# Tower kernel, first gated expert stage: turned combine weights go to DRAM once and come back spread over the partitions for experts 3 to 15; experts 0 to 2 keep the spreading product

## The chip, the cores and the metric

One Trainium2 chip. One program runs on all 8 cores at once, each core with its own input; no core waits for another. The metric is the device time of the slowest core in microseconds. The time before is the median of three runs.

## What is computed

The reference is a tower of four levels on x of shape (2, 64, 128, 64): a tokenizer, and then attention and feed-forward branches in turn. The change lies in the feed-forward branch of the first level, a mixture of 16 gated experts of which each token uses its best two:

```python
def _L0_ffn_ref(x, gate_w, gate_b, w1, w2, w3):
    logits = jnp.einsum('bsd,de->bse', x, gate_w) + gate_b
    probs = jax.nn.softmax(logits, axis=-1)
    top_probs, top_idx = jax.lax.top_k(probs, 2)
    top_probs = top_probs / jnp.sum(top_probs, axis=-1, keepdims=True)
    dispatch = jnp.sum(jax.nn.one_hot(top_idx, n_experts, dtype=x.dtype) * top_probs[..., None], axis=-2)
    h1 = jnp.einsum('bsd,edh->bseh', x, w1)
    h2 = jnp.einsum('bsd,edh->bseh', x, w2)
    hidden = jax.nn.silu(h1) * h2
    expert_out = jnp.einsum('bseh,eho->bseo', hidden, w3)
    return jnp.einsum('bseo,bse->bso', expert_out, dispatch)

h = _L0_tok_ref(x, L0_tok_W)
h = h + _L0_attn_ref(_layernorm(h, axis=-1), L0_attn_W)
h = h + _L0_ffn_ref(_layernorm(h, axis=-1), L0_ffn_gate_w, L0_ffn_gate_b, L0_ffn_w1, L0_ffn_w2, L0_ffn_w3)
```

The model width is 64, an expert's hidden width 128. All arrays are float32.

## The kernel before

Each core holds 1024 tokens of 64 features in SBUF, as 8 tiles of 128 tokens. The stages follow each other as blocks; between two blocks all five engines meet. Constants: P = 128, D = 64, BANK = 512 columns of one PSUM bank, G = 2 halves, TPG = 4 tiles in a half, E0 = 16 experts.

Turned for the products, the tokens lie in `xt`: 128 partitions (64 features of the even tiles above, 64 of the odd tiles below) by 512 columns. So an up product for all tokens is a pair of 64-row products, one for each half of the partitions, into two banks.

**The router** (`Router`, paired) runs inside the normalising stage ahead of the experts. VectorE chooses two experts for each token and makes the weights of the chosen in small steps, each of which releases the next through one counter (`choose`). The last three are L1378, the sum of the two choices (`rt_both`), L1383, its value rounded to the short float format float32r in which TensorE is quicker (the high part), and L1388, what the rounding left (the low part). Both parts stand beside each other in `rt_pair` (`cp`), in 32 columns each. TensorE turns `cp` (L1239, four transposes, after step LAST = 11), and the result is copied to `ct`: one half by VectorE (L1392), one by ScalarE (L1268). On TensorE the first up products of experts 0 to 3 (L1441) run beside the router, and ScalarE activates them (L1467) ahead of its copy. In `ct` partition 64 r + e holds the weights of expert e for the tokens of tile parity r (high part), and partition 64 r + 32 + e the low part. GpSimd clears `cp` and writes the selectors `sel128` (L1276), 2 x 64 columns of ones and zeros for each of 16 experts.

**The expert stage** (`swiglu_experts_stage`) has a loop over experts on each engine, in an order written out by hand:

- TensorE: a spread (L1670), selector of expert e + 2 times `ct`, which puts the expert's weights on all partitions of one PSUM bank; the plain up products of expert e + 4 (L1441 with `xt`); the weighted up products of expert e + 1 (L1441 with `x_xs`); the down products of expert e (L1686), which add up in bank 6.
- ScalarE: silu of the plain up products, into one of six buffers (L1467).
- VectorE: the hidden product of expert e, silu times the weighted up products (L1721), then the weighting of the tokens for expert e + 2, `xt` times the spread weights (L1711, into one of two buffers).
- SyncE: loads for later stages: `mid` and `late` in two halves each (L1654), then the bias strips of the next level's attention (L1655). GpSimd waits for `mid` and `late` before it takes up the root of the next normalisation.

At the end ScalarE copies the sum, TensorE turns it back (L1694), and VectorE adds it to h (L1733). The order on VectorE, whose waits the change touches, is:

```python
weight_tokens(0)
weight_tokens(1)
for e in range(E0):
    dve.wait_ge(silu.sem, silu(e + 1))
    dve.wait_ge(up2.sem, up2(e + 1))
    if e >= 2:
        dve.wait_ge(down.sem, down(e - 1))
    nc.vector.tensor_tensor(hid...)
    if e + 2 < E0:
        weight_tokens(e + 2)
```

Of the kernel before, what the change touches and what calls it, by code (L numbers as in the profile page):

```python
# [28 lines left out]
P = 128  # L29
# [1092 lines left out]
class Router:  # L1122
# [5 lines left out]
    def __init__(self, tw, experts, gate, bias, second_softmax, selectors, ups, next_func, hidden=None, own=False,  # L1128
# [14 lines left out]
        self.LAST = 14 if second_softmax else 11  # L1143
# [126 lines left out]
    def clear(self, pool):  # L1270
# [3 lines left out]
        if self.paired:  # L1274
            pool.memset(self.cp[:, :, :, :, :], 0.0).then_inc(self.cleared.sem, 1)
            pool.tensor_scalar(self.selectors[:, :, :], wide(self.tw.w("pair_rows"), D), 1.0, 1.0, ALU.mult, ALU.mult)  # L1276
        else:
            pool.memset(self.cp[:, :, :, :], 0.0).then_inc(self.cleared.sem, 1)
            pool.tensor_scalar(self.selectors[:, :, :], wide(self.tw.w("expert_rows")[:, 0:self.E], self.selectors.shape[2]),
                               1.0, 1.0, ALU.mult, ALU.mult)  # L1280

    def choose(self, dve):
# [92 lines left out]
        for b in range(self.halves):  # L1375

            wait_step(b, hits + 2)
            done(b, nc.vector.tensor_tensor(both[:, half(b)], c2[:, half(b), 0], c2[:, half(b), 1], ALU.add))  # L1378
        for b in range(self.halves):
# [4 lines left out]
        for b in range(self.halves):  # L1384
# [9 lines left out]
    def passed(self):  # L1394
# [5 lines left out]
        if self.hidden:  # L1400
            self.hidden_made.passed(G)
            self.hidden_kept.passed(G)

# [227 lines left out]
def swiglu_experts_stage(tw, h, ups, later, strips, following):  # L1631
# [11 lines left out]
    FINAL = (7, 0)  # L1643
    with ExitStack() as ctx:
        hid = tw.sb("x0_hid", [P, 2, 2 * BANK], ctx=ctx)
# [4 lines left out]
        def _(sp):  # L1650

            for raw, src in later:
# [11 lines left out]
        def _(pe):  # L1664
# [12 lines left out]
            for e in range(E0):  # L1677
                if e + 2 < E0:
# [25 lines left out]
        def _(dve):  # L1704
            def weight_tokens(e):


                dve.wait_ge(spread.sem, spread(e + 1))
                if e >= 2:
                    dve.wait_ge(up2.sem, up2(e - 1))  # L1710
                nc.vector.tensor_tensor(xs[:, e % 2, :], tw.xt[:, :], ps[:, SPREAD, :], ALU.mult).then_inc(scaled.sem, 1)  # L1711
# [14 lines left out]
            for b in range(G):  # L1726
# [5 lines left out]
                rows = h[:, TPG * b:TPG * b + TPG, :]  # L1732
                nc.vector.tensor_tensor(rows, rows, ps[:, FINAL[b], 0:TPG * D].rearrange("p (k d) -> p k d", d=D),  # L1733
                                        ALU.add).then_inc(y_added.sem, 1)
    for s in (up, up2, spread, silu, scaled, hid_ready, down):
        s.passed(E0)
    for s in (y_copied, y_ready, y_added):
# [842 lines left out]
def vit_tower_kernel(nc, x, wk, early, mid, late, full, row, toeplitz, qk, out):  # L2580

    with ExitStack() as ctx:
# [9 lines left out]
        tw.late = tw.sb("late", [P, tw.late_lay.n])  # L2592
        tw.early_landed, tw.full_landed, tw.row_landed, tw.later_landed, tw.strips_landed, tw.out_landed = (
# [31 lines left out]
        with ExitStack() as l0:  # L2625
# [11 lines left out]
            tw.ct = tw.sb("ct0", [P, BANK], F32R, ctx=l0)  # L2637
            tw.sel128 = tw.sb("sel128", [P, E0 * 2, D], F32R, ctx=l0)
# [264 lines left out]
```

## Time and profile before

| what | before |
|---|---|
| median of 3 runs | 405.63 us (405.03 to 405.75) |
| the profiled execution, its own time | 406.43 us |
| its slowest core (core 0), span | 404.7 us |
| spans of the eight cores | 394.2 to 404.7 us |
| TensorE busy in that span | 343.9 us (85%) |
| VectorE, ScalarE, GpSimd busy | 208.5, 164.5, 53.6 us |
| read from memory, written to it | 14.13 MB, 0.07 MB |

The profile is of the slowest core. Times in it are microseconds from that core's first instruction. A row of the timeline gives start, duration, engine, source line, operation, what is written and read, the count of instructions that were merged, and in brackets how long the engine had been idle and what ended it. A float product stands as two records, a product of rounded operands as one; matmul records overlap, so the distance from start to start is what a product takes of TensorE's time, not the duration of its record.

### The profile page before, as it was taken

To read this page: it belongs to the slowest core of one execution; us is meant where nothing else is said; L and a number is where in the kernel's file an instruction comes from. 1 tells how busy PE (TensorE), PEld (TensorE's weight loads), DVE (VectorE), ACT (ScalarE), POOL (GpSimd) and SP (SyncE) were. 2 spreads that over 40 slices of the span, in tenths; PEclk is the share of its full clock that TensorE was granted. 3 is DMA by queue.
4 is the path that set the end of the run, shared out by engine and by line. 5 is a ranking of instruction groups with operands and counts; after the bars stand their busy time and mean duration, and the time that the engine had idled before them with its cause. 6 is when DMAs were issued, how large, how long until landed. Compare 5 with 4: busy or idle time off the path is not lost. (4 is left out here: it accounts for less than half of the span.)

```text
span 404.7 us, 5457 instructions; the slowest of 8 cores (394.2 to 404.7 us)
## 1 busy us (share of the span) xinstructions
PE 343.9 (85%) x2005; PEld 196.8 (49%) x2005; DVE 208.5 (52%) x602; ACT 164.5 (41%) x305; POOL 53.6 (13%) x77
## 2 busy tenths in 40 slices
PE   4577998899996899589789898988789689999966
PEld 3343565333323456343576665656543455555633
DVE  1035736755565662755552656656352468666241
ACT  1014733333320695150344656465553048555121
POOL 0020005000002020410511121212300200000210
PEclk9998999999998999999657999999999899999985
DMA  8992000495000000010000000000000000000000
GB/s 157 219 264 84 0 2 2 110 306 209 0 0 1 2 0 2 12 41 2 0 2 1 0 2 0 2 0 2 2 1 0 0 2 1 2 0 2 0 2 6
DMA packets 4326, 14.54 MB, mean 36 GB/s; under 512 B 846, under 2 KB 3278, under 8 KB 3788
## 3 DMA queue, kind: packets, MB, share of 16 engines
q1 hardware_dynamic: 4300, 14.20, 13.3%
q8 instruction: 16, 0.26, 0.3%
q14 instruction: 10, 0.08, 0.1%
HBM read 14.13 MB, written 0.07 MB: 35 GB/s over the span
## 5 line engine op out<-in xcount | busy, mean ns | idle before, releaser
L236 PE MATMUL ps<-idle 128*128 128x512 f32 x135 | 48.1, 489 | 15.2 <-PEq L615 5.3
L431 POOL TENSOR_TENSOR ln_rstd<-ln_widened,minus_half 128x4 f32<-128x4 f32 (+1 forms) x31 | 31.9, 1038 | 205.3 <-DVE ln_widened L424 205.3
L236 PEld LDWEIGHTS ps<-idle 128*128 128x128 f32 x135 | 28.8, 229 | 23.9 <-issue 17.6
L663 PEld LDWEIGHTS ps<-w_full,a_prob 128*128 128x128 f32 x256 | 28.2, 143 | 22.7 <-issue 13.1
L757 DVE TENSOR_REDUCE a_raw_max<-ps 128x1 f32<-128x1024 f32 x24 | 29.4, 1224 | 16.7 <-PE ps L648 16.3
L663 PE MATMUL ps<-w_full,a_prob 128*128 128x128 f32 x256 | 35.6, 283 | 1.0 <-ACT a_prob L722 0.3
L681 PE MATMUL ps<-a_prob_t,xn 128*64 128x256 f32 x256 | 32.9, 388 | 0.2 <-issue 0.2
L648 PE MATMUL ps<-xt,a_q 64*128 64x512 f32 x96 | 27.5, 654 | 3.1 <-ACT a_prob L722 3.0
L711 ACT COPY a_prob_t<-ps 128x512 f32<-128x512 f32 x32 | 18.9, 591 | 25.3 <-PE ps L663 25.3
L722 ACT ACTIVATE a_prob<-ps,a_nmax 128x1024 f32<-128x1024 f32 x24 | 26.9, 1120 | 4.7 <-DVE a_nmax L760 4.6
L1467 ACT ACTIVATE x_silus<-ps 128x1024 f32<-128x1024 f32 x16 | 16.1, 1022 | 30.0 <-PE ps L1441 30.0
L1721 DVE TENSOR_TENSOR x_hid<-x_silus,ps 128x1024 f32<-128x1024 f32 x16 | 19.5, 1221 | 16.4 <-PE ps L1441 15.1
L681 PEld LDWEIGHTS ps<-a_prob_t,xn 128*64 128x64 f32 x256 | 16.4, 136 | 9.9 <-issue 3.5
L770 DVE COPY a_prob_t<-ps 128x512 f32<-128x512 f32 x24 | 16.4, 684 | 4.3 <-PE ps L663 4.3
L1441 PE MATMUL ps<-xt,early 64*128 64x512 f32 x64 | 17.6, 636 | 0.5 <-ACT x_silus L1467 0.5
L1686 PE MATMUL ps<-x_hid,w_full 128*64 128x512 f32 x64 | 17.3, 618 | 0.4 <-DVE x_hid L1721 0.4
L1441 PE MATMUL ps<-x_xs,early 64*128 64x512 f32 x64 | 16.9, 605 | 0.0
L819 POOL TENSOR_TENSOR h<-h,a_y 128x128 f32<-128x128 f32 x12 | 5.5, 457 | 74.8 <-DVE a_y L800 74.3
L321 PE MATMUL ps<-series,taps 128*64 128x256 f32 x64 | 10.0, 487 | 5.4 <-DMA series<-in_x 5.4
L1851 DVE TENSOR_TENSOR xp_hid<-xp_a,ps 128x1024 f32<-128x1024 f32 x7 | 8.5, 1220 | 9.7 <-PE ps L1772 9.6
L1711 DVE TENSOR_TENSOR x_xs<-xt,ps 128x512 f32<-128x512 f32 x16 | 11.0, 688 | 4.0 <-PE ps L1670 4.0
L648 PEld LDWEIGHTS ps<-xt,a_q 64*128 64x128 f32 x96 | 7.6, 190 | 10.9 <-issue 5.4
(248 smaller groups left out, 555.8 us busy)
## 6 DMA issues: line engine op xcount, KB each, us to landing
bias_strips<-in_toeplitz SPq DMA_DIRECT2D x1, 4096.0 KB, 20.3
w_full<-in_full SPq DMA_DIRECT2D x1, 2109.0 KB, 23.3
early<-in_early SPq DMA_DIRECT2D x2, 1028.0 KB, 16.4
mid<-in_mid SPq DMA_DIRECT2D x2, 866.0 KB, 9.3
series<-in_x SPq DMA_DIRECT2D x2, 576.0 KB, 9.6
series<-in_x SPq DMA_DIRECT2D x2, 448.0 KB, 12.8
qk_rows<-in_qk SPq DMA_DIRECT2D x1, 512.0 KB, 3.6
wk_rows<-in_wk SPq DMA_DIRECT2D x1, 370.1 KB
```

The costliest lines, as they stand in the source:

```text
L236: self.nc.tensor.matmul(self.ps[:, bank, :], self.idle[:, 0:P], self.idle[:, :], start=True, stop=True)
L431: pool.tensor_tensor(self.rstd[:, t], self.widened[:, t], self.tw.minus_half[:, t], ALU.pow)\
L648: mm = nc.tensor.matmul(ps[:, S_BANK + 2 * (i % 2) + r, :], query(g, j, nt)[row], keys[row, :], start=True, stop=True)
L663: mm = nc.tensor.transpose(ps[:, T_BANK + half, k * P:(k + 1) * P], prob[:, u % 2, (4 * half + k) * P:(4 * half + k + 1) * P], tw.w("ident"))
L681: mm = nc.tensor.matmul(ps[64 * j:64 * j + 64, O_BANK + g % 2, 0:Q], value(members[j], 2 * (w % 4) + w // 4), prob_t[:, g % 2, j, w, :], s ...
L711: nc.scalar.copy(prob_t[:, g % 2, j, 4:8, nt * P:(nt + 1) * P], ps[:, T_BANK + 1, :].rearrange("p (a b) -> p a b", a=4)).then_inc(pt_secon ...
L722: nc.scalar.activation(prob[:, i % 2, :], source, ACT.Exp, bias=nmax[:, i:i + 1], scale=scale, accum_out=total[:, g, nt, j:j + 1]).then_in ...
L757: nc.vector.tensor_reduce(raw_max[:, i:i + 1], source, AX.X, ALU.max, negate=True)\
L770: nc.vector.tensor_copy(prob_t[:, g % 2, j, 0:4, nt * P:(nt + 1) * P], ps[:, T_BANK, :].rearrange("p (a b) -> p a b", a=4)).then_inc(pt_fi ...
L1441: mm = nc.tensor.matmul(tw.ps[:, bank + r, :], tw.early[row, first:first + H0], tokens[row, :], start=True, stop=True)
L1686: mm = nc.tensor.matmul(ps[D * r:D * r + D, Y, :], tw.w("l0_w3")[:, e * D:(e + 1) * D], hid[:, e % 2, r * BANK:(r + 1) * BANK], start=(e = ...
L1721: nc.vector.tensor_tensor(hid[:, e % 2, :], silus[:, e % ups.buffers, :], tw_banks(tw, ups.second_bank(e)), ALU.mult)\
```

## The change

The router makes only the plain float sum and writes it straight to the high columns of `cp` (the low columns stay zero), so LAST is 9. `ct` and the selectors become plain float, and the selectors are written for three experts only. In the expert stage SyncE first writes `ct` to the DRAM tensor `spread_rows` (128 x 512), waits until that has landed, and issues 26 loads: for each expert from 3 to 15 and each half of the partitions one row of `spread_rows`, repeated for 64 partitions of `x_rows`. The loads of `mid`, `late` and the strips follow behind them. TensorE spreads for experts 0, 1 and 2 only. VectorE's weighting of experts 3 to 15 waits for the two loads of that expert and reads `x_rows` in SBUF. The sum, the copies and the number of up and down products stay.

```diff
--- before.py
+++ after.py
@@ -1140,7 +1140,7 @@
         self.GAP = 3
         self.TURN = 5
         self.SHARE = 8
-        self.LAST = 14 if second_softmax else 11
+        self.LAST = 14 if second_softmax else 9 if paired else 11
     def after(self, step, b):
@@ -1273,7 +1273,8 @@
         pool.memset(self.lg[:, :, :], -3.0e38).then_inc(self.cleared.sem, 1)
         if self.paired:
             pool.memset(self.cp[:, :, :, :, :], 0.0).then_inc(self.cleared.sem, 1)
-            pool.tensor_scalar(self.selectors[:, :, :], wide(self.tw.w("pair_rows"), D), 1.0, 1.0, ALU.mult, ALU.mult)
+            pool.tensor_scalar(self.selectors[:, :, :], wide(self.tw.w("pair_rows")[:, 0:self.selectors.shape[1]], D),
+                               1.0, 1.0, ALU.mult, ALU.mult)
         else:
             pool.memset(self.cp[:, :, :, :], 0.0).then_inc(self.cleared.sem, 1)
             pool.tensor_scalar(self.selectors[:, :, :], wide(self.tw.w("expert_rows")[:, 0:self.E], self.selectors.shape[2]),
@@ -1375,13 +1376,17 @@
         for b in range(self.halves):
             wait_step(b, hits + 2)
-            done(b, nc.vector.tensor_tensor(both[:, half(b)], c2[:, half(b), 0], c2[:, half(b), 1], ALU.add))
-        for b in range(self.halves):
+            if self.paired:
+                done(b, nc.vector.tensor_tensor(self.parts(b, 0)[0], self.by_pair(c2[:, half(b), 0]),
+                                                self.by_pair(c2[:, half(b), 1]), ALU.add))
+            else:
+                done(b, nc.vector.tensor_tensor(both[:, half(b)], c2[:, half(b), 0], c2[:, half(b), 1], ALU.add))
+        for b in range(0 if self.paired else self.halves):
             wait_step(b, hits + 3)
             high, whole = self.parts(b, 0)
             done(b, nc.vector.tensor_copy(high.bitcast(F32R), whole))
-        for b in range(self.halves):
+        for b in range(0 if self.paired else self.halves):
             wait_step(b, hits + 4)
             (low, whole), high = self.parts(b, 1), self.parts(b, 0)[0]
@@ -1402,6 +1407,9 @@
             self.hidden_kept.passed(G)
+BY_PRODUCT = 3
 class SwigluUps:
@@ -1641,7 +1649,10 @@
     y_copied, y_ready, y_added = (tw.counter(x) for x in ("x_ycopied", "x_yready", "x_yadded"))
     Y, SPREAD = 6, 7
     FINAL = (7, 0)
+    weights_out = nc.alloc_semaphore("x0_weights_out")
+    spread_landed = {e: nc.alloc_semaphore(f"x0_landed{e}") for e in range(BY_PRODUCT, E0)}
     with ExitStack() as ctx:
+        rows = tw.sb("x0_rows", [P, E0 - BY_PRODUCT, BANK], ctx=ctx)
         hid = tw.sb("x0_hid", [P, 2, 2 * BANK], ctx=ctx)
         yt = tw.sb("x0_yt", [P, BANK], ctx=ctx)
         block = ctx.enter_context(nc.Block())
@@ -1649,6 +1660,14 @@
         @block.sync
         def _(sp):
+            sp.dma_start(tw.spread_rows, tw.ct[:, :]).then_inc(weights_out, 16)
+            sp.wait_ge(weights_out, 16)
+            for e in range(BY_PRODUCT, E0):
+                for r in range(2):
+                    sp.dma_start(rows[D * r:D * r + D, e - BY_PRODUCT, :],
+                                 tw.spread_rows[D * r + e:D * r + e + 1, :].to_broadcast([D, BANK]))\
+                        .then_inc(spread_landed[e], 16)
             for raw, src in later:
                 for half in range(2):
                     sp.dma_start(raw[64 * half:64 * half + 64, :], src).then_inc(tw.later_landed, 16)
@@ -1675,7 +1694,7 @@
             spread_over_rows(1)
             ups.weighted_products(pe, 0)
             for e in range(E0):
-                if e + 2 < E0:
+                if e + 2 < BY_PRODUCT:
                     spread_over_rows(e + 2)
                 if ups.ahead < e + ups.ahead < E0:
                     ups.products(pe, e + ups.ahead)
@@ -1705,10 +1724,16 @@
             def weight_tokens(e):
-                dve.wait_ge(spread.sem, spread(e + 1))
                 if e >= 2:
                     dve.wait_ge(up2.sem, up2(e - 1))
-                nc.vector.tensor_tensor(xs[:, e % 2, :], tw.xt[:, :], ps[:, SPREAD, :], ALU.mult).then_inc(scaled.sem, 1)
+                if e < BY_PRODUCT:
+                    dve.wait_ge(spread.sem, spread(e + 1))
+                    weights = ps[:, SPREAD, :]
+                else:
+                    dve.wait_ge(spread_landed[e], 32)
+                    weights = rows[:, e - BY_PRODUCT, :]
+                nc.vector.tensor_tensor(xs[:, e % 2, :], tw.xt[:, :], weights, ALU.mult).then_inc(scaled.sem, 1)
             weight_tokens(0)
             weight_tokens(1)
@@ -1729,11 +1754,12 @@
                     dve.wait_ge(y_added.sem, y_added(1))
                     following.begin(dve, h)
                 dve.wait_ge(y_ready.sem, y_ready(b + 1))
-                rows = h[:, TPG * b:TPG * b + TPG, :]
-                nc.vector.tensor_tensor(rows, rows, ps[:, FINAL[b], 0:TPG * D].rearrange("p (k d) -> p k d", d=D),
+                tokens = h[:, TPG * b:TPG * b + TPG, :]
+                nc.vector.tensor_tensor(tokens, tokens, ps[:, FINAL[b], 0:TPG * D].rearrange("p (k d) -> p k d", d=D),
                                         ALU.add).then_inc(y_added.sem, 1)
-    for s in (up, up2, spread, silu, scaled, hid_ready, down):
+    for s in (up, up2, silu, scaled, hid_ready, down):
         s.passed(E0)
+    spread.passed(BY_PRODUCT)
     for s in (y_copied, y_ready, y_added):
         s.passed(G)
@@ -2590,6 +2616,7 @@
         tw.minus_half = tw.sb("minus_half", [P, NT])
         tw.mid = tw.sb("mid", [P, tw.mid_lay.n])
         tw.late = tw.sb("late", [P, tw.late_lay.n])
+        tw.spread_rows = nc.dram_tensor("spread_rows", (P, BANK), F32).ap()
         tw.early_landed, tw.full_landed, tw.row_landed, tw.later_landed, tw.strips_landed, tw.out_landed = (
             nc.alloc_semaphore(name) for name in ("early_landed", "full_landed", "row_landed", "later_landed",
                                                   "strips_landed", "out_landed"))
@@ -2634,8 +2661,8 @@
                                 lambda g, j: h[:, QT * (2 * g + j):QT * (2 * g + j + 1), :],
                                 beside=lambda pool: await_weights(tw, pool), following=norm_r0, warm=6,
                                 opening=QueryOpening(tw, qt, early_part("l0_attn")))
-            tw.ct = tw.sb("ct0", [P, BANK], F32R, ctx=l0)
-            tw.sel128 = tw.sb("sel128", [P, E0 * 2, D], F32R, ctx=l0)
+            tw.ct = tw.sb("ct0", [P, BANK], ctx=l0)
+            tw.sel128 = tw.sb("sel128", [P, BY_PRODUCT * 2, D], ctx=l0)
             ups = SwigluUps(tw, l0)
             norm_stage(tw, h, router=Router(tw, E0, early_part("l0_gate"), tw.r("l0_gate_b"), False,
                                             tw.sel128, ups, ACT.Silu, paired=True), norm=norm_r0)
```

TensorE, from the start of the expert block; the rows of before (`sel` is the selector, `ct` the turned weights, `early` the weights of the up products, `x_xs` the weighted tokens):

```order
L1663 UNCONDITIONAL_BRANCH
L1670 MATMUL ps<-ct,sel 128x512
L1441 MATMUL ps<-xt,early 128x512 x2
L1670 MATMUL ps<-ct,sel 128x512
L1441 MATMUL ps<-x_xs,early 128x512 x2
L1670 MATMUL ps<-ct,sel 128x512
L1441 MATMUL ps<-x_xs,early 128x512 x2
L1686 MATMUL ps<-x_hid,w_full 64x512 x2
L1670 MATMUL ps<-ct,sel 128x512
L1441 MATMUL ps<-xt,early 128x512 x2
L1441 MATMUL ps<-x_xs,early 128x512 x2
L1686 MATMUL ps<-x_hid,w_full 64x512 x2
```

The same place on TensorE in the changed kernel:

```order
L1682 UNCONDITIONAL_BRANCH
L1689 MATMUL ps<-ct,sel 128x512
L1449 MATMUL ps<-xt,early 128x512 x2
L1689 MATMUL ps<-ct,sel 128x512
L1449 MATMUL ps<-x_xs,early 128x512 x2
L1689 MATMUL ps<-ct,sel 128x512
L1449 MATMUL ps<-x_xs,early 128x512 x2
L1705 MATMUL ps<-x_hid,w_full 64x512 x2
L1449 MATMUL ps<-xt,early 128x512 x2
L1449 MATMUL ps<-x_xs,early 128x512 x2
L1705 MATMUL ps<-x_hid,w_full 64x512 x2
```

From the fourth spread on, that of expert 3, the spreads are gone: plain pair, weighted pair and down products follow each other directly.

SyncE in the expert block, changed kernel (before, the block had only the last three of these rows, L1654 and L1655 there):

```order
L1660 UNCONDITIONAL_BRANCH [waits barrier_Pool_Activation_PE_DVE_SP_release]
L1664 DMA spread_rows<-ct 128x512
L1668 DMA x_rows<-spread_rows 64x512 [waits x0_weights_out]
L1668 DMA x_rows<-spread_rows 64x512 x25
L1673 DMA mid<-in_mid 64x3464 x2
L1673 DMA late<-in_late 64x644 x2
L1674 DMA bias_strips<-in_toeplitz 128x8192
```

The three rows of loads for later stages now stand behind one write, one wait and 26 loads.

VectorE in the expert block, changed kernel, with its waits:

```order
L1736 TENSOR_TENSOR x_xs<-xt,ps 128x512 [waits x0_spread] x2
L1746 TENSOR_TENSOR x_hid<-x_silus,ps 128x1024 [waits x0_up2,x0_silu]
L1736 TENSOR_TENSOR x_xs<-xt,ps 128x512 [waits x0_spread,x0_up2]
L1746 TENSOR_TENSOR x_hid<-x_silus,ps 128x1024 [waits x0_up2,x0_silu]
L1736 TENSOR_TENSOR x_xs<-xt,x_rows 128x512 [waits x0_landed3,x0_up2]
L1746 TENSOR_TENSOR x_hid<-x_silus,ps 128x1024 [waits x0_down,x0_up2,x0_silu]
```

The order is that of before; what the weighting of expert 3 waits for is now a landing, and the hidden product of expert 2 stands behind it.

## Rows read from the trace of the kernel before

**Rows 1.** The page's first line: the slowest core's span and the range.
```profile
span 404.7 us, 5457 instructions; the slowest of 8 cores (394.2 to 404.7 us)
```

**Rows 2.** Stretches: length, busy time (count) of each engine, granted clock, DMA share, GB/s.
```profile
core 0: us, PE busy (x) PEld busy (x) DVE busy (x) ACT busy (x) POOL busy (x), PEclk, DMA share, GB/s
83.00:117.00 34.00, 34.00 (x133) 10.91 (x131) 19.49 (x21) 10.24 (x10) 0.00 (x0) 1.00 0.39 140
...
core 0: us, PE busy (x), PEclk, DMA share, GB/s
...
182.00:230.00 48.00, 41.34 (x232) 0.79 0.00 1
...
core 2: us, PE busy (x), PEclk, DMA share, GB/s
...
182.00:230.00 48.00, 39.41 (x290) 1.00 0.00 1
```

**Rows 3.** Timeline of one expert in the middle of the stage.
```profile
95.44 1.08 PE L1686 MATMUL ps<-x_hid,w_full 128*64 128x512 f32 x4
95.61 1.22 DVE L1721 TENSOR_TENSOR x_hid<-x_silus,ps 128x1024 f32<-128x1024 f32 x1 [1.29 <-PE ps L1441]
96.45 0.50 PE L1670 MATMUL ps<-ct,sel 128*128 128x512 f32 x1
96.88 1.13 PE L1441 MATMUL ps<-xt,early 64*128 64x512 f32 x4
96.99 0.69 DVE L1711 TENSOR_TENSOR x_xs<-xt,ps 128x512 f32<-128x512 f32 x1 [0.15 <-PE ps L1670]
98.06 1.02 ACT L1467 ACTIVATE x_silus<-ps 128x1024 f32<-128x1024 f32 x1 [2.33 <-PE ps L1441]
98.80 1.08 PE L1686 MATMUL ps<-x_hid,w_full 128*64 128x512 f32 x4
```

**Rows 4.** Timeline of TensorE at the end of the stage.
```profile
120.60 1.08 PE L1686 MATMUL ps<-x_hid,w_full 128*64 128x512 f32 x4
121.61 1.13 PE L1441 MATMUL ps<-x_xs,early 64*128 64x512 f32 x4
122.67 1.08 PE L1686 MATMUL ps<-x_hid,w_full 128*64 128x512 f32 x4
```

**Rows 5.** Timeline of TensorE: nine rounded products; two full float products of another stage.
```profile
64.18 2.31 PE L236 MATMUL ps<-idle 128*128 128x512 f32 x9 [0.48 <-PEq L615]
...
305.05 1.88 PE L1551 MATMUL ps<-xp_a,w_full 128*128 128x512 f32 x4
```

**Rows 6.** Timeline: end of the router and start of the stage.
```profile
71.71 1.94 ACT L1467 ACTIVATE x_silus<-ps 128x1024 f32<-128x1024 f32 x2 [0.31 <-PE ps L1441]
71.97 0.31 DVE L1383 CAST rt_pair<-rt_both 128x64 fp32r<-128x64 f32 x2
72.20 0.35 DVE L1388 TENSOR_TENSOR rt_pair<-rt_both,rt_pair 128x64 f32<-128x64 f32 x2
72.51 0.66 PE L1239 MATMUL ps<-w_full,rt_pair 128*128 128x128 f32 x4
73.54 0.37 ACT L1268 CAST ct<-ps 128x256 fp32r<-128x256 f32 x1
74.20 0.47 PE L1670 MATMUL ps<-ct,sel 128*128 128x512 f32 x1 [1.04 <-PEq L502]
```

**Rows 7.** Issues on SyncE's queue (timeline), then issues with KB each and us to landing.
```profile
74.16 1.11 SPq L1654 DMA_DIRECT2D mid<-in_mid  x2
75.32 1.80 SPq L1654 DMA_DIRECT2D late<-in_late  x2
...
bias_strips<-in_toeplitz SPq DMA_DIRECT2D x1, 4096.0 KB, 20.3
...
qk_rows<-in_qk SPq DMA_DIRECT2D x1, 512.0 KB, 3.6
...
out_h<-h SPq DMA_DIRECT2D x1, 64.0 KB, 1.6
```

**Rows 8.** A stretch in which loads to 64 partitions run (columns as rows 2).
```profile
76.00:78.00 2.00, 2.00 (x8) 0.79 (x9) 1.35 (x2) 0.81 (x1) 0.00 (x0) 1.00 0.92 226
```

**Rows 9.** First use of what is loaded: GpSimd's root (timeline), VectorE's reads of the strips.
```profile
127.44 1.06 POOL L431 TENSOR_TENSOR ln_rstd<-ln_widened,minus_half 128x4 f32<-128x4 f32 x1 [58.79 <-DVE ln_widened L424]
...
L747 DVE CUSTOM_DVE_ANT_0 a_logits<-ps,bias_strips x8: 1224/1225/1226, 137.7 to 152.2; 128x1024 f32<-128x1024 f32 x8
```

## The prediction

> **What bounds the kernel now.** I read the first line of the page and the table of stretches by core first, then the timeline of one expert, then the two ends of the expert stage, and last the DMA issues. The slowest core spans 404.7 us [rows 1]. The change lies in the sixteen-expert stage, which TensorE begins at 74.20. There the granted clock is 1.00 and TensorE is busy 34.00 of 34.00 us, with VectorE at 19.49 and ScalarE at 10.24 [rows 2]. So this stage ends when TensorE has issued its products, and a product taken off TensorE is time off the span, as long as no new wait comes.
>
> One expert shows it [rows 3]. The down products of one expert start at 95.44 and of the next at 98.80: 3.36 us. In between lie down products 1.01 (95.44 to 96.45), one spread 0.43 (96.45 to 96.88) and two pairs of up products 1.92 (96.88 to 98.80, so 0.96 each). VectorE needs 1.22 for the hidden product and 0.69 for the weighted tokens, 1.91 of the 3.36; ScalarE needs 1.02. At the end of the stage, where no spread and no plain up pair is left, down to weighted pair is again 1.01 (120.60 to 121.61), and a lone pair before a down takes 1.06 (121.61 to 122.67) [rows 4]. The 1.01 before a pair is the same with and without a spread between, so removing a spread saves its full 0.43 and no cost of switching comes back.
>
> **The change part by part.**
>
> *Thirteen spreads go.* Each has the form of the row at 96.45 and takes 0.43 from start to next start [rows 3]: 13 x 0.43 = 5.6 us, all on TensorE's gapless path. The period becomes 2.93 us for eleven experts, and 2.07 (1.06 + 1.01) for the two late experts whose period was 2.50. VectorE's 1.91 stays under both. For a pair, ScalarE starts its activation 1.18 after the pair starts (96.88 to 98.06) and takes 1.02; the next pair of that kind now comes 2.93 after, so 0.7 is left. The hidden product must be done before the down products one period later; it starts about 1.2 after its pair and takes 1.22, and these down products come at least 3.13 after (1.06 + 1.01 + 1.06), so 0.7 is left here too, in the short periods.
>
> *Three spreads turn from the rounded to the full float product.* Both operands of L1670 are now plain float. A full 128x512 product of 128 rows stands as two records: two products take 1.88, hence about 0.9 each; nine rounded ones take 2.31, 0.24 to 0.26 each [rows 5]. The added cost is 0.66 each, 2.0 us for three. Low end: 0.43 each, if the 0.43 in place simply doubles (1.3 in all). High end: the whole 0.9 each, 2.7. I take 2.0, since it is a difference of two like rows. These lie on the path too: TensorE goes without a pause from one to the next.
>
> *The weighted tokens read SBUF and not PSUM for thirteen experts.* Same form, 128x512; I keep 0.69. If it became half as long or half as long again, VectorE's load would be 1.6 to 2.3 of 2.93: no change of the sum.
>
> *Two router steps go* (L1383, L1388). The turn product needs the last, which ends at 72.55; but TensorE is itself busy with up products until then, and the stage begins only when ScalarE has copied its half of the turned weights at 73.54, after four activations that end at 73.65 and don't depend on these steps [rows 6]. I take 0; bounds are 0 and the steps' own 0.6 gained. Their absence is hidden by those activations. The selector on GpSimd shrinks from 2048 to 384 columns; nobody waits for it.
>
> *The new chain of transfers.* SyncE writes the turned weights (256 KB), waits, and issues 26 loads of 128 KB. An issue costs 0.55 by the row at 74.16 (two in 1.11), and 0.9 by the next (two in 1.80). Landing from issue took 1.6 us for 64 KB to memory and 3.6 for 512 KB [rows 7]; between them by size, 256 KB gives 2.5 and 128 KB 1.9. So the write is in at 74.2 + 2.5 = 76.7, the pair for expert 3 is issued by 77.8 and lands at about 79.7. With both ends unfavourable (3.6 for either, 0.9 an issue) it is 74.2 + 3.6 + 1.8 + 3.6 = 83.2. When is it needed? By the steps above, with three long spreads, down of expert 1 starts at 83.6, the weighted pair of expert 3 at 85.5 and down of expert 2 at 86.5. On VectorE the weighting of expert 3 stands ahead of the hidden product of expert 2 (1.22), so it must start by about 84.4. That is 4.7 us of cover, 1.2 at the bad end. Supply after that: two issues in 1.1 us, or 256 KB at the 226 GB/s of a stretch of loads to 64 partitions [rows 8], 1.2 us; use: 2.93 us per expert. The margin only grows.
>
> The Trainium skill, "DMA: Bandwidth & Descriptors", section "Anatomy of one DMA", puts a fixed cost of about 2.0 us plus bytes over 436 GB/s on one transfer (fitted on GpSimd's path). An estimate from it is 2.6 for the write and 2.3 for a load, which would move the first arrival from 79.7 to about 80.2 and leave the sum as it is.
>
> *What is queued behind.* The loads of mid, late and the bias strips move behind the 26. Before, the strips landed 20.3 after their issue, 23 us after the stage's start. Now they begin at about 76.7 + 26 x 0.58 = 92 (0.58: 128 KB at 226 GB/s) and land at about 115, mid and late at about 105. GpSimd waits for mid and late ahead of its root at 127.44, VectorE reads the strips first at 137.7 [rows 9]; less the 3.6 gained these are 123.8 and 134.1. Cover: 18 us each. Price 0; once it is gone, each us late is a us on the span.
>
> Sum: -5.6 + 2.0 = -3.6 us. The profiled execution took 406.43 (404.7 of span and 1.7 around it), so it would be 402.8; it stands 0.8 above the median of the runs, 405.63. Against that median: 402.0. By the bounds: -5.6 + 1.3 - 0.6 = -4.9 (400.7) and -5.6 + 2.7 = -2.9 (402.7).
>
> **The rivals.**
>
> *A. The transfers go one after another, and the stage becomes bound by them (slower).* If each 128 KB load must have landed before the next moves, an expert costs 2 x 1.9 = 3.8 us, more than the 2.93 it is used in. Expert 3 lands at 80.5, expert 15 at 80.5 + 12 x 3.8 = 126.1; it is needed at 84.4 + 10 x 2.93 + 2 x 2.07 = 117.8. That is 8.3 us of wait; mid and late, issued behind, land at about 137 where GpSimd would want them at 132: 5 more. Together -3.6 + 8.3 + 5 = +10: 415. It decides from (117.8 - 80.5)/12 = 3.1 us per expert. Against it: the two loads of mid were issued 0.5 apart and their DMA engines ran at 226 GB/s at once [rows 7, 8]. For it: no row shows many small loads back to back after a write. The Trainium skill, same page, "Rules for kernel authors", says that two transfers to disjoint halves of the partitions serialize as they share the same engines, and that transfers under 64 KB mostly pay overhead; the trace agrees on the first as far as bandwidth goes, 226 GB/s there [rows 8], and a fixed cost paid in series would be this rival.
>
> *B. The first rows come late, once.* Something unseen in the write and read of the same memory adds 5 to 8 us: then weighting of expert 3 stalls by up to 3.6, TensorE behind it, and the later experts are in time. Result 402.3 to 405.6. Against: the landings above.
>
> *C. The clock falls elsewhere.* In 182 to 230 core 0 had 0.79 granted and core 2 had 1.00 [rows 2], and they span 404.7 and 394.2 [rows 1]. Everything after the stage comes 3.6 us earlier, so the low stretches of the slowest core may fall on more or less work. One more stretch of 8 us at 0.79 is worth 8 x 0.21 = 1.7 us either way: 400.3 or 403.7; two of them against us give 405.4. For: the cores differ in just this. Against: the slowest of eight came out at 405.03 to 405.75 in three runs, so the eight average it out.
>
> *D. Something else holds TensorE in the shorter period, so that the removed spreads give nothing.* Then only the 2.0 remains: 406 to 407.6. Against: the two places with 0.7 us of room counted above.
>
> **How the numbers follow.** Forecast as summed 0.72, C 0.14, B 0.06, A 0.05, D 0.03. About 0.2% (0.8 us) is what a measurement of this kernel can tell from no change: same is 404.8 to 406.4. Faster: 0.72 + 0.12 of C + 0.04 of B = 0.88. Same: 0.02 of C, 0.02 of B, 0.01 of D = 0.05. Slower: A and the rest of D, 0.07. The range 400.0 to 404.4 holds the forecast with its bounds, most of C and half of B, some 0.85. The likeliest time is 402.0.
>
> **What the changed profile would show.** Spread rows: three, each with two matmul records, about 1.1 from start to the next pair. From down to down 2.93 us in the middle and 2.07 for the late experts; the stage's last down products start about 3.6 earlier relative to its first spread. Among the waits in the stage no VectorE wait on the loaded rows; if there is one on the first, B holds, if on the later ones with a period over 2.93, A. DMA busy in the stage to about 115, and no wait on GpSimd's root. The forecast is wrong if the period in the middle is over 3.0, if a spread costs over 1.4, or if the other stages differ by over 1.5 us.

## The result and the profile after

The changed kernel took 400.37 us (median of 4 runs, 399.76 to 402.28) beside 405.33 us before (404.56 to 405.75): ratio 0.9895, 95% interval 0.9853 to 0.9938, so 2.5 to 6.0 us less (4.3 by the ratio, 5.0 by the two medians). Medians are over all runs; the ratio and its interval leave out executions in which the cores of one half of the chip ran at a lower granted clock. The prediction was 402.0 in a range of 400.0 to 404.4. The profiled execution took 400.89 us with a slowest core of 399.1 (core 2), where before it was 406.43 and 404.7.

I call "the stage" the time from the first spread to the start of the last down product. Before it ran from 74.20 [rows 6] to 124.6 on core 0. The row of that line in the kernel before (count, shortest, middle and longest duration, first and last start, form), and one of the down products near its end:

```profile
L1686 PE MATMUL ps<-x_hid,w_full x64: 592/618/643, 78.6 to 124.6; 128*64 128x512 f32 x64
...
118.10 1.08 PE L1686 MATMUL ps<-x_hid,w_full 128*64 128x512 f32 x4
```

and the two lines of the changed kernel, core 2:

```profile
L1689 PE MATMUL ps<-ct,sel x6: 592/630/697, 72.9 to 77.6; 128*128 128x512 f32 x6
...
L1705 PE MATMUL ps<-x_hid,w_full x64: 592/618/643, 79.2 to 119.6; 128*64 128x512 f32 x64
```

So 50.4 us have become 46.7: 3.7 less. It is the same on all eight cores (50.4 on each before, 46.6 or 46.7 on each after), and it is the number by which the experiments below are read.

Timeline of TensorE and of the weighting, changed kernel, core 2: the first two spreads, two experts of the middle, and the end.

```profile
72.91 1.10 PE L1689 MATMUL ps<-ct,sel 128*128 128x512 f32 x2 [1.04 <-PEq L502]
73.94 1.13 PE L1449 MATMUL ps<-xt,early 64*128 64x512 f32 x4
75.00 1.13 PE L1689 MATMUL ps<-ct,sel 128*128 128x512 f32 x2
76.06 1.13 PE L1449 MATMUL ps<-x_xs,early 64*128 64x512 f32 x4
...
80.56 0.68 DVE L1736 TENSOR_TENSOR x_xs<-xt,x_rows 128x512 f32<-128x512 f32 x1
...
85.08 1.08 PE L1705 MATMUL ps<-x_hid,w_full 128*64 128x512 f32 x4
86.09 1.13 PE L1449 MATMUL ps<-xt,early 64*128 64x512 f32 x4
87.06 1.02 PE L1449 MATMUL ps<-x_xs,early 64*128 64x512 f32 x4
88.01 1.08 PE L1705 MATMUL ps<-x_hid,w_full 128*64 128x512 f32 x4
...
113.49 1.08 PE L1705 MATMUL ps<-x_hid,w_full 128*64 128x512 f32 x4
114.50 1.13 PE L1449 MATMUL ps<-x_xs,early 64*128 64x512 f32 x4
115.56 1.08 PE L1705 MATMUL ps<-x_hid,w_full 128*64 128x512 f32 x4
```

A spread now stands as two records and takes 1.03 to 1.06 to the next product, where it took 0.43 [rows 3]. From down to down it is 2.93 us (85.08 to 88.01) where it was 3.36, and 2.07 at the end (113.49 to 115.56) where it was 2.50 (118.10 to 120.60, the second in [rows 4]). Down to pair is still 1.01. The weighting of expert 3 reads `x_rows` and starts 7.65 us after the first spread without having waited.

The transfers of the same core, issues first, then KB each and microseconds to landing:

```profile
72.87 0.33 SPq L1664 DMA_DIRECT2D spread_rows<-ct  x1
75.56 16.44 SPq L1668 DMA_DIRECT2D x_rows<-spread_rows  x26
92.05 1.24 SPq L1673 DMA_DIRECT2D mid<-in_mid  x2
93.32 1.91 SPq L1673 DMA_DIRECT2D late<-in_late  x2
95.28 0.66 SPq L1674 DMA_DIRECT2D bias_strips<-in_toeplitz  x1
...
bias_strips<-in_toeplitz SPq DMA_DIRECT2D x1, 4096.0 KB, 22.0
x_rows<-spread_rows SPq DMA_DIRECT2D x26, 128.0 KB, 3.1
...
spread_rows<-ct SPq DMA_DIRECT2D x1, 256.0 KB, 2.7
```

The write landed in 2.7 us (forecast 2.5), an expert's two loads went out every 1.26 us (16.44 / 13; forecast 1.2), but a load took 3.1 us to land where I had 1.9. And not every core has it so well. On core 6 the middle landing was 5.7 us and VectorE did wait for the rows of expert 3 (the first spread; the waits of the stage; the weighting itself, start and duration):

```profile
70.42 1.10 PE L1689 MATMUL ps<-ct,sel 128*128 128x512 f32 x2 [1.04 <-PEq L502]
...
DVE x_xs L1736 <- DMA x_rows<-spread_rows: 2.3, 1, 2.3
...
80.42 0.69 DVE L1736 TENSOR_TENSOR x_xs<-xt,x_rows 128x512 f32<-128x512 f32 x1 [2.28 <-DMA x_rows<-spread_rows]
```

So this weighting began 10.0 us after the first spread. The prediction put the last harmless moment at 84.4 - 74.2 = 10.2. Core 7 was the same, and the stage of both is as long as that of the others: two of eight cores used the cover nearly to its end, and nothing was lost. GpSimd's root waited for VectorE, not for a landing, on all cores; core 2:

```profile
122.41 1.06 POOL L431 TENSOR_TENSOR ln_rstd<-ln_widened,minus_half 128x4 f32<-128x4 f32 x1 [56.43 <-DVE ln_widened L424]
```

Where do the 5.0 us come from, if the stage gives 3.7? On the two profiled slowest cores the difference is 5.6: 3.7 in the stage, 1.3 because the first spread comes at 72.9 and not at 74.2, 0.6 behind the stage. Nothing ties the last two to the change: the first spread came between 70.2 and 74.2 on the eight cores before (mean 71.9) and between 70.0 and 73.7 after (71.5), and what follows the stage took 272.7 to 282.6 before (mean 278.0) and 278.4 to 280.7 after (279.5). The slowest of eight is the worst sum of these two.

### The profile page after: what moved, and what is told of

The parts are those of the page before. It is cut to its first block and busy times, and to the rows that moved or that the text cites. A ratio compares the mean times of both kernels' runs of the same rounds, so it can differ in the third digit from the quotient of the medians.

```text
span 399.1 us, 5460 instructions; the slowest of 8 cores (396.2 to 399.1 us)
## 1 busy us (share of the span) xinstructions
PE 338.6 (85%) x1995; PEld 193.5 (48%) x1995; DVE 206.9 (52%) x598; ACT 164.5 (41%) x305; POOL 52.2 (13%) x77
## 5 line engine op out<-in xcount | busy, mean ns | idle before, releaser
L2264 ACT ACTIVATE xt<-ps,w_full 128x256 f32<-128x256 f32 x12 | 6.8, 563 | 13.6 <-PE ps L2359 13.3
```

## The experiments

Two theories stood at the start. Theory 1: the change is worth the stage's 3.7 us and nothing else. Theory 2: the earlier start of all that follows is worth another 1 to 1.5 us by where the clock falls. The rivals of the prediction were tried too, by making them happen.

**The changed kernel again**, unaltered, on two chips.

> The changed kernel unaltered, timed once more. Theory 1 (the whole gain is the 3.7 us that the expert stage is shorter, 46.7 against 50.4 us from the first spread to the last down product; the rest of the 5.0 us measured is the scatter of the start and of the clock): 401.6 us, 3.2 to 4.2 below before. Theory 2 (the earlier start of all that follows is worth another 1 to 1.5 us by where the clock falls): 400.4, 4.7 to 5.2 below before.

> The changed kernel once more, since the last chip scattered by some tens of us, and as the measure for the kernels sent with it. Theory 1 (stage's 3.7 us only): 3.2 to 4.2 us below before. Theory 2 (clock adds): 4.7 to 5.2 below. Stage 46.6 us on all cores for both.

On the first chip the runs scattered too far to read a time (before 404.8 to 450.2, changed 401.6 to 427.2). On the second: 400.67 us (12 runs) beside 405.12 before, ratio 0.9907, interval 0.9860 to 0.9954. That is 1.9 to 5.7 us less; the point is 3.8, and the two medians differ by 4.5, so the time of the slowest core lies between the theories and decides little. The mean span of all eight cores is steadier. Over the runs that the ratio uses it was 400.1 us before (8 runs, 397.6 to 401.9) and 396.5 changed (12 runs, 394.7 to 397.6): 3.6 less, 2.3 to 4.9 as a 95% interval. Stage 46.6 or 46.7 on all cores in both profiles. What followed the stage took 273.4 to 279.8 in one (mean 275.5) and 273.5 to 280.7 in the other (278.2), where it was 278.0 before and 279.5 in the first profile of the changed kernel. Theory 1 fits, and theory 2, which wanted 4.7 to 5.2, isn't needed; as an effect of some 1 us it isn't excluded.

**Idle products in place of the time gained.**

```diff
+                if e in (4, 5, 6, 7):
+                    tw.keep_warm(SPREAD, 4)
```

> The changed kernel with 16 idle products on TensorE inside the expert loop (four each in experts 4 to 7), 16 x 0.24 = 3.8 us, so that all that follows starts as late as before the change. Theory 1: the gain is the stage's alone, so the time is that of before within 0.6 us (405.0 to 406). Theory 2 (clock): before plus nothing too, but the changed kernel and this one differ by 5 us and not by 3.8. A third (the loads or the new DRAM tensor change something outside the stage): the time stays 1 to 1.5 us below before, at 404.

The sixteen idle products cost 4.5 us in place, 0.28 each, and not 3.8 (stage 51.2, which is 0.8 longer than before). The chip was the scattered one: the two quickest runs took 407.1 and 408.3, above all forecasts, and 0.8 of it is the longer stage. So the third outcome, a time below before, did not appear. Between theories 1 and 2 this run decides nothing.

**All experts by the float spread, no transfers.**

```diff
-BY_PRODUCT = 3
+BY_PRODUCT = 16
-            sp.dma_start(tw.spread_rows, tw.ct[:, :]).then_inc(weights_out, 16)
...
```

> All sixteen experts by the full float spread, no write and no loads (router and plain float as in the changed kernel). By the sum a full float spread costs 0.43 + 0.63 us in place: 16 x 0.63 = 10.1 us more than before, stage 60.5 us, time 415.5. Rival (the float spread overlaps its neighbours in the middle of the stage, so that it costs less there, 0.43 more as a doubling would be): 16 x 0.43 = 6.9, stage 57.3, time 412.

Stage 60.3 or 60.4 us on every core: 10.0 above before, 0.63 for each of sixteen. The quickest run took 414.6 (forecast 415.5). In the middle of the stage, core 4:

```profile
95.17 1.08 PE L1697 MATMUL ps<-x_hid,w_full 128*64 128x512 f32 x4
96.18 1.12 PE L1681 MATMUL ps<-ct,sel 128*128 128x512 f32 x2
97.24 1.13 PE L1449 MATMUL ps<-xt,early 64*128 64x512 f32 x4
98.20 1.02 PE L1449 MATMUL ps<-x_xs,early 64*128 64x512 f32 x4
99.15 1.08 PE L1697 MATMUL ps<-x_hid,w_full 128*64 128x512 f32 x4
```

The spread takes 1.06 and the period is 3.98, against 0.43 and 3.36. The doubling that I had as the low end is wrong, the difference of two like rows was right. It also says what the float format is worth alone: without the transfers this change would be a loss of 10 us.

**Rounded weights.** The turned weights and the selectors are in the rounded format; what the rounding loses is left out, in the three spreads and in the thirteen transferred rows alike.

```diff
...
-            tw.ct = tw.sb("ct0", [P, BANK], ctx=l0)
+            tw.ct = tw.sb("ct0", [P, BANK], F32R, ctx=l0)
-            tw.sel128 = tw.sb("sel128", [P, BY_PRODUCT * 2, D], ctx=l0)
+            tw.sel128 = tw.sb("sel128", [P, BY_PRODUCT * 2, D], F32R, ctx=l0)
```

> The changed kernel with turned weights and selectors in the rounded float format (the parts lost in rounding are left out), so that the three spreads are short again. By the sum: three spreads 0.63 shorter each, stage 46.7 - 1.9 = 44.8 us, and total 1.9 below the changed kernel, if the rows of expert 3 are in time 1.9 us earlier (the cover was 4.7 by the prediction, but on the cores whose first rows landed 6.5 us after issue it was used up, so there it predicts a wait of 1.5 to 2 us and no gain). Rival (no core is late): 1.9 on all eight cores.

Stage 44.7 or 44.8 on all eight cores, 1.9 less, as the sum has it. VectorE waited for the rows of expert 3 on seven cores, 0.2 to 1.3 us, and so used them 6.2 to 7.4 us after the first spread; no core lost anything. My fear for the slow cores did not come true in this profile: none had rows as late as cores 6 and 7 above. The total (first chip again) can't be read.

**The two router steps put back**, in plain float.

```diff
-        self.LAST = 14 if second_softmax else 9 if paired else 11
+        self.LAST = 14 if second_softmax else 11
...
-            done(b, nc.vector.tensor_copy(high.bitcast(F32R), whole))
+            done(b, nc.vector.tensor_copy(high if self.paired else high.bitcast(F32R), whole))
...
```

> The two router steps put back on VectorE (copies and differences in plain float), all else as changed. By the sum they are hidden by ScalarE's four activations: the distance from the last of these to the first spread stays (2.5 us from the start of the last pair of activations, 70.42, to the first spread, 72.91), stage 46.6, time the same. Rival: they were on the path, and the first spread comes 0.6 us later after that pair.

From the start of the last pair of activations to the first spread: before 71.71 to 74.20 [rows 6], changed 70.42 to 72.91 (2.49 both), with the steps back 70.17 to 72.67 (2.50), core 3, with a stage of 46.6 or 46.7 on all cores:

```profile
70.17 1.94 ACT L1472 ACTIVATE x_silus<-ps 128x1024 f32<-128x1024 f32 x2 [0.32 <-PE ps L1446]
...
70.66 0.36 DVE L1390 TENSOR_TENSOR rt_pair<-rt_both,rt_pair 128x64 f32<-128x64 f32 x2
70.97 0.66 PE L1239 MATMUL ps<-w_full,rt_pair 128*128 128x128 f32 x4
...
72.67 0.67 PE L1686 MATMUL ps<-ct,sel 128*128 128x512 f32 x1 [1.04 <-PEq L502]
```

The steps are worth nothing; the activations hide them.

**One expert's loads at a time**: rival A made on purpose.

```diff
                         .then_inc(spread_landed[e], 16)
+                sp.wait_ge(spread_landed[e], 32)
```

> SyncE waits after each expert's two loads until they have landed, which is rival A of the prediction made on purpose. An expert then costs two issues (1.2 us) and a landing alone (2.7 to 3.1): 3.3 to 3.7 us where it is used in 2.93. Expert 3's rows come 6.3 us after the first spread, expert 15's some 48 to 51, and are wanted 43.6 after it: 4 to 7 us of wait in the second half of the stage, stage 51 to 54; mid and late follow behind and GpSimd waits for them some 5 to 8 us more. Total 9 to 15 us above the changed kernel. Rival (the decision point of 3.1 us per expert is wrong, the cover lasts): stage 46.6.

Core 2, SyncE's queue, VectorE's wait, and GpSimd's root:

```profile
73.82 44.10 SPq L1668 DMA_DIRECT2D x_rows<-spread_rows  x26
120.30 1.11 SPq L1674 DMA_DIRECT2D mid<-in_mid  x2
...
DVE x_xs L1737 <- DMA x_rows<-spread_rows: 15.1, 10, 2.7
...
132.67 1.03 POOL L431 TENSOR_TENSOR ln_rstd<-ln_widened,minus_half 128x4 f32<-128x4 f32 x1 [68.50 <-DMA late<-in_late]
```

An expert costs (120.30 - 73.82) / 13 = 3.6 us here. VectorE waits ten times, and the stage is 53.0 us, 6.4 longer. GpSimd then waits for `late`: its root comes 8.6 us behind the last down product (124.1), where in the changed kernel it comes 2.8 behind (122.4 against 119.6): 5.8 more. Rival A had 8.3 and 5 for 3.8 us per expert; with 3.6 its formula gives 80.5 + 12 x 3.6 - 117.8 = 5.9 for the first, against 6.4. Six cores lie at 53.0 to 55.1. Cores 4 and 5 lie at 72: there a load landed in 4.0 to 4.2 us in the middle, an expert took (138.52 - 74.09) / 13 = 5.0 us, and the whole took 430.3 and 436.2 us, 29 or more above the changed kernel, where 9 to 15 were expected. The mechanism and its price on the other cores were right; that two neighbouring cores can have slower transfers was not foreseen, and the total was missed by it.

**Every row loaded twice**, once into a spare tile.

```diff
...
+                    for k in range(COPIES):
+                        sp.dma_start(spare[D * r:D * r + D, COPIES * (e - BY_PRODUCT) + k, :], row).then_inc(spare_landed, 16)
...
```

> Every row is loaded twice, once into a spare tile (52 loads, 6.8 MB): 2.4 to 2.6 us per expert against 2.93 of use, so no wait on the rows and stage 46.6. Mid, late and the strips move 16 us further back: mid and late land about 47 us after the first spread (wanted by GpSimd 49.5 after it), the strips about 61 after it (wanted 61). If the cover is what the prediction counted, 0 to 3 us are lost and those behind the stage, none in it.

Missed: the stage was 46.7 us on one core and 47.8 to 51.5 on the other seven. On core 2 VectorE waited eight times for 10.2 us, the first time 4.0; its first spread was at 73.5, so that the first rows were used 11.8 us after it:

```profile
L1739 DVE TENSOR_TENSOR x_xs<-xt,x_rows x13: 684/692/694, 85.3 to 120.2; 128x512 f32<-128x512 f32 x13
```

The issues nearly kept their pace, 0.68 us each on the average of 52 (76.21 to 111.38), so 2.7 per expert, still under 2.93. But a load took 4.8 to 6.7 us to land in the middle, by core, and not 3.1 (spare and used copies alike: 6.5 and 6.7 on core 2), and the margin did not grow from expert to expert. The time wasn't lost in issuing. Core 2 in this run, then core 2 in the changed kernel, in a stretch in which both issue loads at the same pace (columns as [rows 2]; the last two are the busy share of the DMA engines and GB/s):

```profile
78.00:84.00 6.00, 6.00 (x24) 1.63 (x25) 2.94 (x3) 1.02 (x1) 0.00 (x0) 1.00 0.88 69
...
78.00:84.00 6.00, 6.00 (x25) 1.88 (x26) 4.61 (x6) 1.02 (x1) 0.00 (x0) 1.00 0.65 209
```

The engines were busier here and moved a third. Why two loads of one row do that is open. GpSimd waited for `late` on seven of eight cores, where I had 0 to 3 us of loss; on core 2 its root came at 129.20, 4.2 behind the last down product (125.0), so 1.4 late beyond the loss in the stage. The times were 407.1 and 419.2 us. The cover that the prediction called "only growing" holds at the change's own load and not at twice that.

**The loads behind mid, late and the strips.**

```diff
             sp.dma_start(tw.spread_rows, tw.ct[:, :]).then_inc(weights_out, 16)
+            for raw, src in later:
...
+            sp.dma_start(strips[0][:, :, :], strips[1]).then_inc(tw.strips_landed, 16)
             sp.wait_ge(weights_out, 16)
...
```

> The write first, then mid, late and the strips, and the 26 loads behind them. The strips landed 23 us after the stage's start, so the first rows come about 26 us after the first spread and not 6; they are wanted 10.2 after it. VectorE waits some 16 us once, on expert 3, and then no more: stage 62 to 64, total 15 to 17 above the changed kernel. Rival (the queue of small loads overtakes the strips): stage 46.6.

VectorE, core 2:

```profile
101.85 0.69 DVE L1736 TENSOR_TENSOR x_xs<-xt,x_rows 128x512 f32<-128x512 f32 x1 [21.52 <-DMA x_rows<-spread_rows]
```

One wait of 17.7 to 21.5 us and none after it; stage 63.8 to 67.4, time 421.3 and 425.8. A small load queued behind a large one waited for it: the middle landing was 18.3 to 21.0 us, by core. That the change puts its 26 loads first is a condition of its gain.

**Two experts by product, and the mixed form.** Three kernels tried for a better version. In `two` BY_PRODUCT is 2. The mixed form keeps the rounded high and low parts of the kernel before for the spreads, writes the plain sum into sixteen columns of `cp` that were unused, and copies the turned weights a second time in plain float for the write:

```diff
...
+            return halves[:, :, :, k, 0:self.E], halves[:, :, :, 0, self.E:2 * self.E]
...
+            if self.paired:
+                nc.vector.tensor_copy(tw.ct_plain[:, self.w * g:self.w * g + self.w], tw.ps[:, self.TURN + g, 0:self.w])
...
-            sp.dma_start(tw.spread_rows, tw.ct[:, :]).then_inc(weights_out, 16)
+            sp.dma_start(tw.spread_rows, tw.ct_plain[:, :]).then_inc(weights_out, 16)
...
-                                 tw.spread_rows[D * r + e:D * r + e + 1, :].to_broadcast([D, BANK]))\
+                                 tw.spread_rows[D * r + E0 + e:D * r + E0 + e + 1, :].to_broadcast([D, BANK]))\
...
```

> Experts 0 and 1 by product, fourteen by transfer: one full float spread less, 1.06 us, if the rows of expert 2 are there in time. They are wanted some 6.0 us after the first spread and by the landings seen they come 6.1 to 10 after it. So VectorE waits on expert 2's rows on every core, 0.2 to 4 us, and what of it is over 0.1 goes on the path: stage 45.7 to 49.5 by core, slowest core the same as the changed kernel or up to 3 us slower. Rival (VectorE's wait is covered by TensorE's products ahead, as on the two cores that waited 2.3 us for nothing): stage 45.6 on every core and 1.06 us faster.

> Rounded high and low parts for four spreads, plain sums in sixteen unused columns for the transfers, and a second copy of the turned weights in plain float. By the sum: twelve rounded spreads fewer than before, 12 x 0.43 = 5.2, stage 45.2 us on all cores, no wait on the loads; ScalarE's second copy delays the block's start by 0.37. Together 4.8 below before, 1.1 below the changed kernel.

> As mixed4, with three spreads: stage 44.8 where the rows of expert 3 are in time, start 0.37 later: 1.5 below the changed kernel. On cores whose first rows land late VectorE waits for them, 0.2 to 1.3 us as in the kernel with rounded weights, and there TensorE still lost nothing. Rival: one core in a slow pair loses what it gains and the time is that of the changed kernel.

`two`: VectorE waited for rows on all cores (0.8 to 2.0 us), and the stage was 46.0 on six cores, 46.3 and 46.6 on two. Of the 1.06 us, 0.4 goes at once: without the third spread the first down products wait for VectorE. Core 7, the worst:

```profile
74.06 1.99 PE L1449 MATMUL ps<-x_xs,early 64*128 64x512 f32 x8
76.58 1.08 PE L1705 MATMUL ps<-x_hid,w_full 128*64 128x512 f32 x4 [0.54 <-DVE x_hid L1746]
77.59 1.13 PE L1449 MATMUL ps<-xt,early 64*128 64x512 f32 x4
78.99 1.13 PE L1449 MATMUL ps<-x_xs,early 64*128 64x512 f32 x4 [0.27 <-DVE x_xs L1736]
```

`mixed4`: stage 45.2 or 45.3, no wait on the rows. `mixed3`: stage 44.7 or 44.8 on all cores, though VectorE waited up to 2.3 us for expert 3; core 6:

```profile
67.62 1.94 ACT L1480 ACTIVATE x_silus<-ps 128x1024 f32<-128x1024 f32 x2 [0.32 <-PE ps L1454]
...
70.40 0.47 PE L1694 MATMUL ps<-ct,sel 128*128 128x512 f32 x1 [1.32 <-PEq L502]
...
76.81 0.69 DVE L1741 TENSOR_TENSOR x_xs<-xt,x_rows 128x512 f32<-128x512 f32 x1 [0.33 <-DMA x_rows<-spread_rows]
```

The second copy delays the first spread from 2.49 to 2.78 us behind the activations, 0.3 and not 0.37. So mixed3 stands 1.9 - 0.3 = 1.6 us below the changed kernel by its stage and start. Its cover is used up, though: on core 0 the weighting of expert 3 began 8.3 us after the first spread, and with short spreads the last harmless moment is 10.2 - 1.9 = 8.3. Times on the same chip: mixed3 399.81 us (6 runs, 398.57 to 400.92; ratio to before 0.9851, interval 0.9777 to 0.9924), changed 400.67, two 400.54 (6 runs), mixed4 402.4 with scattered runs (398.9 to 431.6). All intervals overlap: the stage shows mixed3 ahead, the total time doesn't settle it.

## Why the prediction came out

**What bounds the stage.** Right: TensorE gapless, and time taken off it came off the span.

**Thirteen spreads, 5.6 us.** Right: the period fell by 0.43 in the middle and at the end alike.

**Three float spreads, 2.0 us.** Right in kind, 0.66 against 0.63 measured, 1.9 in all. Forecast for the stage -3.6, measured -3.7 (before 50.4, after 46.7).

**SBUF in place of PSUM for the weighting.** Right: 0.68 against 0.69.

**Router steps, 0.** Right, shown by putting them back.

**The chain of transfers.** Priced too low in one term: a load of 128 KB was to land in 1.9 us, interpolated between 64 and 512 KB [rows 7]. It took 2.7 at the least, 3.1 in the middle on a quiet core, and up to 6.9 in the profile after. The first rows were forecast 5.5 us after the first spread, with 4.7 of cover. Where VectorE waited for them, so that its start shows the arrival, they came after 6.2 to 7.4 us (`rounded`), 6.4 to 8.3 (`mixed3`) and 10.0 (cores 6 and 7 of the changed kernel), the last with 0.2 of cover left. The conclusion held because the deadline was worked out well (10.2; down of expert 1 came 9.25 after the first spread on core 6, 79.67 - 70.42, forecast 9.4), not the arrival; that the slow pair stayed inside it was also luck. Both rows of the interpolation were single transfers on an idle queue; a stream of small ones was not in the trace. The estimate worked out in the prediction from the Trainium skill, "DMA: Bandwidth & Descriptors", section "Anatomy of one DMA", was 2.3 for a load; it too lies below the 2.7 that the quickest took. For the write its 2.6 agrees with the 2.7 here; over the eight cores the write took 2.6 to 3.6.

**"The margin only grows."** Right for the load as it is (1.26 us per expert against 2.93), wrong as a general statement, by the run with twice the loads.

**What is queued behind.** Right that nobody waited, a little late in both: counted from the first spread, mid was issued after 19.1 us (92.05 - 72.91; forecast 92 - 74.2 = 17.8) and the strips landed after 44.4 (95.28 + 22.0 - 72.91; forecast 40.8). Of the 18 us of cover that took 3.6.

**Rivals.** A and B did not happen in the changed kernel. A would need the fixed part of each load to be paid in series; two loads went out every 1.26 us while each took 3.1 to land, so it wasn't. A happens when forced, at the price and beyond the point that were worked out, on six of eight cores; B was within 0.2 us of happening on two cores. (B's stall was written as up to 3.6 us; 8 us on top of the 79.7 passes 84.4 by 3.3.) D is refuted by the periods. C, the clock, is the one that can't be told from scatter in the slowest core's time; the mean over the cores, 3.6 less, shows none of it.

**The size of the total.** 402.0 forecast, 400.4 and 400.7 measured, 405.3 and 405.1 before. The gain of 3.6 lies inside both intervals; by the ratios the gain was 4.3 and 3.8, by the medians 5.0 and 4.5. By the profiles the excess is not in the stage and not tied to anything that the change touches, and the mean span of the eight cores, 3.6 less, has no excess. Whether what the slowest core shows beyond that is all scatter stays open.

## What to carry to other kernels

Where a product only copies a row over the partitions, its cost is its time between its neighbours on a gapless TensorE; a transfer can do the same off that path, if the first rows' deadline is worked out through the engine that waits in order. Keep as many products as cover the first landing on the core that has it worst, not on the quiet one, and put these loads ahead of any large transfer on the queue. Judge such a change by the length of the stage on every core: it repeated to 0.1 us, where the total scattered by 2 us or more.

## What the runs showed of the hardware that was not expected

- Small loads on one queue don't keep a fixed time to land: 128 KB took 2.9 us in the middle with two outstanding, 3.1 in the stream of 26 on a quiet core, 4.8 to 6.7 in the stream of 52, at nearly the same pace of issue (0.6 to 0.7 us each).
- Neighbouring cores can have slow transfers together: cores 6 and 7 in the profile after (5.7 us in the middle, against 3.1 to 4.2 on the others), cores 4 and 5 in the run with one expert at a time (4.0 and 4.2 against 2.9, and a stage of 72 against 53 to 55 us). In 76 to 78 of the profile after, while the first rows were loading, the DMA engines of core 6 were busy 0.87 and moved 68 GB/s; those of core 3, which was at the same point (first spread at 70.7, on core 6 at 70.4) but whose neighbour came 2.2 us later, were busy 0.54 and moved 195.
- Which pairs are slow goes with how near in time the two cores reach the stage. In the nine profiles with the loads in one stream and ahead of mid (36 pairs: cores 0 and 1, 2 and 3, and so on), the first spreads of the two cores lay 0.8 us or less apart in 14 pairs, and in each of them the slower core's middle landing was 4.1 to 5.7 us; they lay 1.3 us or more apart in 17, and there no core's was over 3.7. In the five between it was 3.6 to 5.3. Each core's times count from its own first instruction, so this is a correlation and its cause is open. For this change it means that whether the first rows come near their deadline is decided by how the neighbours happen to fall.
- A float product of 128x512 costs 1.06 us between 64-row products where the rounded one costs 0.43: 0.63 more for each of sixteen.
